# Experts chosen batch by batch, token lists and gathered tiles, and results combined in the last turn

## The diff under test

The first part now also chooses the expert of each token, batch by batch, with twelve small operations on VectorE, an exponential on ScalarE, running counts on GpSimd and two small matmuls (`rank_tokens`). Each expert has a list of token numbers in DRAM with room for all tokens; GpSimd scatters the numbers (4 bytes a token) to it, and SyncE writes each batch's normalised rows to DRAM in their own order. In the second part a table of 14 small operations gives each tile its expert and its place in the lists. A tile's list is read 10 steps before the tile, and GpSimd gathers its rows from DRAM 5 steps before it. The tiles stand at steps 32 to 276 of the second part's 320 instead of 66 to 310. `expert_out` is read back at step 8 of the last turn; the tanh, the combination and the store of the first seven batches are spread over that turn, and the last batch is made ready up to its product with the projected attention, which follows in two halves. Removed functions are in the listing above.

```diff
-FIRST_TURNS = range(-1, B + 1)
+FIRST_TURNS = range(-1, B + 2)
...
-FINISH_AT, STATS2_AT, RSTD2_AT, NORM2_AT = 18, 19, 20, 25
+FINISH_AT, STATS2_AT, RSTD2_AT, RMS_AT, NORM2_AT, ROWS_AT = 18, 19, 20, 21, 25, 27
+
+LOGIT_STEPS, CHOICE_STEPS, EXP_AT, CUM_AT, RANK_AT, PLACE_AT = (36, 37, 38, 39), (0, 1, 8, 9, 10, 11, 12, 13), 1, 2, 7, 12
+CHOICE_OPS = len(LOGIT_STEPS) + len(CHOICE_STEPS)
+ONEHOT_OP, PLACED_OP, SCORE_OP = 5, 8, 11
...
+    if batch(t - 2) and step == RANK_AT:
+        out.append(("rk", t - 2, 0))
...
-FIRST_TILE, LAST_TILE = STEPS + 26, STEPS * B - 10
-FETCH_FROM = 21
-TX, TH, TM, TY = 0, 2, 4, 6
+FIRST_TILE, LAST_TILE = 32, STEPS * (B - 1) - 4
+TABLE_AT, FETCH_FROM = 14, 21
+LIST, GATHER, TX, TH, TM, TY = -10, -5, 0, 2, 4, 6
...
+def y_tanh_step(m):
+
+    return Y_TANH_AT + m * (STEPS - 1 - Y_TANH_AT) // (B * NB - 1)
+
+
+def gates_at(step, after):
+
+    return [b for b in range(B) if y_tanh_step(NB * b + NB - 1) + after == step]
...
-        sorted_rows = nc.dram_tensor("sorted_rows", (TILES * P, ROW), F32, kind="Internal").ap()
+        rows = nc.dram_tensor("rows", (B * T, D), F32, kind="Internal").ap()
+        token_list = nc.dram_tensor("token_list", (LIST_TILES * P, 1), I32, kind="Internal").ap()
...
+        row_out = sg
+        nobody = xn2.rearrange("p n d -> p (n d)")[:, 0:LIST_TILES].bitcast(I32)
...
+                sp.wait_ge(nobody_done, 1)
+                sp.dma_start(token_list.rearrange("(p c) a -> p (c a)", p=P), nobody).then_inc(filled, 16)
+
+            def write_rows(b):
+                wait_for(sp, rows_done, b, NB - 1)
+                sp.dma_start(rows.rearrange("(b n p) d -> b p n d", n=NB, p=P)[b], row_out).then_inc(rows_written, 16)
...
-                if t == 1 and step == 10:
+                if t == 0 and step == 10:
                     fill()
+                if batch(t - 1) and step == ROWS_AT + 1:
+                    write_rows(t - 1)
...
-            def fetch_tile(k):
+            def fetch_weights(k):
 
                 if k >= TRING:
-
                     wait_for(sp, tile_done, k - TRING, 0)
+                expert = sp.value_load(tile_expert[0:1, k:k + 1], min_val=0, max_val=E - 1)
+                sp.dma_start(w_tile[:, k % TRING], experts[:, expert, :]).then_inc(w_tile_in[k % TRING], 16)
+
+            def fetch_list(k):
+
+                if k == 0:
+                    sp.wait_ge(table, TABLE_OPS)
+                    sp.wait_ge(listed, 16 * B * NB)
                 if k >= IN_RING:
                     sp.wait_ge(tile_out_done[k % IN_RING], 16 * (k // IN_RING))
-                expert = sp.value_load(tile_expert[0:1, k:k + 1], min_val=0, max_val=E - 1)
-                sp.dma_start(w_tile[:, k % TRING], experts[:, expert, :]).then_inc(w_tile_in[k % TRING], 16)
-                sp.dma_start(tile_in[:, k % IN_RING], sorted_rows.rearrange("(n p) c -> n p c", p=P)[k])\
-                    .then_inc(tile_in_done[k % IN_RING], 16)
+                row = sp.value_load(tile_row[0:1, k:k + 1], min_val=0, max_val=LIST_TILES - 1)
+                sp.dma_start(tile_tok[:, k % IN_RING:k % IN_RING + 1],
+                             token_list.rearrange("(n p) a -> p n a", p=P)[:, row, :]).then_inc(tile_list_in[k % IN_RING], 16)
+
+            def load_y(b):
+
+                if b == 0:
+                    for i in range(IN_RING):
+                        sp.wait_ge(tile_out_done[i], 16 * len(range(i, TILES, IN_RING)))
+                    wait_for(sp, scores_done, B - 2, STEPS - 1)
+                sp.dma_start(y[b], expert_out.rearrange("(b n p) d -> b p n d", n=NB, p=P)[b]).then_inc(batch_in[b], 16)
+
+            def write_out(b):
+                wait_for(sp, result_done, b, 0)
+                sp.dma_start(out.rearrange("b (n p) d -> b p n d", p=P)[b], x_all[:, b]).then_inc(out_written, 16)
 
             def second_step(t, step):
                 for kind, b, k in second_events(t, step):
                     if kind == "m":
                         max_rows(b, k)
                     if kind == "ty" and b + TRING < TILES:
-                        fetch_tile(b + TRING)
+                        fetch_weights(b + TRING)
                 if batch(t + 2) and STACK_AT <= step < STACK_AT + 12:
                     stack(t + 2, 2 * (step - STACK_AT))
                     stack(t + 2, 2 * (step - STACK_AT) + 1)
-                if t == 1 and step == FETCH_FROM:
-                    sp.wait_ge(route, ROUTE_SCORE)
-                    sp.wait_ge(exp_route, 1)
+                if t == 0 and step == FETCH_FROM:
+                    sp.wait_ge(table, TABLE_OPS)
                     sp.wait_ge(b1_ready, 1)
                     sp.wait_ge(experts_in, 12 * 16)
-                    for i in range(SRING):
-                        sp.wait_ge(sorted_in[i], 16 * B * NB // SRING)
                     for k in range(TRING):
-                        fetch_tile(k)
+                        fetch_weights(k)
+                for k in tiles_at(t, step, LIST):
+                    fetch_list(k)
+                if t == B - 1 and Y_AT <= step < Y_AT + B:
+                    load_y(step - Y_AT)
+                if t == B - 1:
+                    for b in gates_at(step, 4):
+                        write_out(b)
...
+            for b in range(B - 1):
+                if y_tanh_step(NB * b + NB - 1) + 4 >= STEPS:
+                    write_out(b)
+            half = NB // 2
+            for part in range(2):
+                sp.wait_ge(last_done, part + 1)
+                sp.dma_start(out.rearrange("b (n p) d -> b p n d", p=P)[B - 1][:, half * part:half * (part + 1)],
+                             x_all[:, B - 1, half * part:half * (part + 1)]).then_inc(out_written, 16)
+            sp.wait_ge(out_written, 16 * (B + 1))
...
+            def rank_tokens(b):
+
+                bank = take("rk", b, 0)
+                wait_for(pe, cum_step, b, NB - 1)
+                pe.wait_ge(before_done, 3)
+                pe.matmul(bank[:, 0:NB * E], before[:], onehot[:, NB * b:NB * b + NB].rearrange("p n e -> p (n e)"),
+                          start=True, stop=False, skip_group_check=True)
+                last = pe.matmul(bank[:, 0:NB * E], ones[:], cum[:, b % 2].rearrange("p n e -> p (n e)"), start=False,
+                                 stop=True, skip_group_check=True)
+                if b == B - 1:
+                    last = pe.matmul(bank[:, NB * E:NB * E + E], ones[:], cum[:, B % 2, 0], start=False, stop=True,
+                                     skip_group_check=True)
+                last.then_inc(made["rk"].sem, 1)
...
+            def exp_logits(b):
+                wait_for(act, choice, b, 2)
+                nc.scalar.activation(expd[:], shifted[:], ACT.Exp).then_inc(exp_logits_done.sem, 1)
...
+                if t == B - 1:
+                    for m in range(B * NB):
+                        if y_tanh_step(m) == step:
+                            tanh_y(*divmod(m, NB))
+
+            def tanh_y(b, n):
+                if n == 0:
+                    act.wait_ge(batch_in[b], 32)
+                nc.scalar.activation(y_tanh[:, b, n], y[b][:, n], ACT.Tanh, scale=score[:, NB * b + n:NB * b + n + 1])\
+                    .then_inc(y_tanh_done.sem, 1)
...
-                    wait_for(dve, x1_done, b - 1, 0)
+                    dve.wait_ge(rows_written, 16 * b)
...
+            def rows_of(b):
+
+                wait_for(dve, rms_step, b, 4)
+                for i in range(NB):
+                    nc.vector.tensor_scalar(row_out[:, i], x_all[:, b, i], mean_var[:, 1, i, 0:1], rms[:, 4, i:i + 1],
+                                            ALU.subtract, ALU.mult).then_inc(rows_done.sem, 1)
+
+            def choose(b, n):
+
+                if n > 0:
+                    wait_for(dve, choice, b, n - 1)
+                batch_rows = slice(NB * b, NB * b + NB)
+                wide = lambda view: view[:, :, None].to_broadcast([P, NB, E])
+                eighth = eighths[:, None, :].to_broadcast([P, NB, E])
+                if n == 0:
+                    bank = misc_wait(dve, "lg", b, 0)
+                    if b > 0:
+                        wait_for(dve, exp_logits_done, b - 1, 0)
+                    ins = nc.vector.tensor_tensor(logits[:], bank[:, 0:NB * E].rearrange("p (n e) -> p n e", e=E),
+                                                  wide(rms[:, 3]), ALU.mult)
+                elif n == 1:
+                    ins = nc.vector.tensor_reduce(top[:], logits[:], AX.X, ALU.max)
+                elif n == 2:
+                    ins = nc.vector.tensor_tensor(shifted[:], logits[:], wide(top), ALU.subtract)
+                elif n == 3:
+                    dve.wait_ge(eighths_done, 1)
+                    ins = nc.vector.scalar_tensor_tensor(out=pick[:], in0=shifted[:], scalar=0.0, in1=eighth,
+                                                         op0=ALU.is_lt, op1=ALU.add)
+                elif n == 4:
```

(241 more changed lines are left out.)

250 lines of the change are left out of this document (43 added, 207 removed).

## What the kernel has to compute

```python
# layer 1: x = x + attn0(LN(x)) * silu(ffn0(LN(x)))       (first part of the kernel)
xn = layernorm(x)
s = attn1(xn)                      # 16 heads, causal, softmax, @ Wout + bout
# ffn1(xn): one of 8 experts for each token
xr = xn * rsqrt(mean(xn * xn) + 1e-6) * rms_w
scores = softmax(xr @ gate_w.T)    # [b, t, 8]
e, top = argmax(scores), max(scores)
y = (silu(xr @ W1[e] + b1[e]) @ W2[e] + b2[e]) * top
out = x + s * silu(y)
```

## Baseline

| | |
|---|---|
| time, median of 3 runs | 930.84 us (929.48 to 931.06) |
| profiled execution: its own time, its span | 933.6 us, 931.8 us |
| TensorE busy, share of the span | 762.5 us, 82% |
| VectorE | 556.9 us, 60% |
| ScalarE | 467.5 us, 50% |
| GpSimd | 426.9 us, 46% |
| mean granted TensorE clock, of full speed | 0.914 |

### Its profile

How to read it: one execution, slowest core, us unless ns; L and a number is a source line. 1 busy time by engine, 2 the same in 40 slices (tenths; PEclk the granted TensorE clock), 3 DMA queues, 4 the chain that set the end, 5 groups by cost and what they waited for, 6 DMA issues and landing times.

```text
span 931.8 us, 15977 instructions
## 1 busy us (share of the span) xinstructions
PE 762.5 (82%) x5531; PEld 385.9 (41%) x5531; DVE 556.9 (60%) x1335; ACT 467.5 (50%) x912; POOL 426.9 (46%) x601
## 2 busy tenths in 40 slices
PE   3488898999999998788768858989898989888860
PEld 1224343434343443344333425555555555454430
DVE  4234636353535343367879847778887876775326
ACT  1366666666666655511344434555545544554651
POOL 4454444444444344435456843544545353423325
PEclk9689999999999999895778879999999988999975
DMA  3996955555555555326022153252534324222133
GB/s 80 123 156 74 183 69 69 69 69 69 69 68 68 68 70 68 43 99 152 4 40 51 36 131 103 66 119 75 106 124 96 104 69 100 93 96 93 65 91 90
DMA packets 78256, 79.69 MB, mean 86 GB/s; under 512 B 9511, under 2 KB 70929, under 8 KB 78176
## 3 DMA queue, kind: packets, MB, share of 16 engines
q1 hardware_dynamic: 75040, 73.66, 42.2%
q0 software_dynamic: 2272, 4.22, 1.6%
q10 hardware_dynamic: 864, 0.79, 0.8%
HBM read 13.37 MB, written 9.34 MB: 24 GB/s over the span
## 4 chain that ended last, share of the span: by engine, by line
PE 52%; DVE 15%; issue 11%; POOL 9%; ACT 8%; SPq 3%; DMA 1%; ACTq 0%; POOLq 0%; DVEq 0%
PE av_er L771 8%; PE ring_mr_pv L990 6%; PE ring_mr_pv L755 6%; DVE ffn_stack L1573 4%; PE misc L1044 4%; PE misc L1036 4%; PE av_er L971 3%; PE misc L809 3%; PE misc L796 3%; PE ring_mr_pv L949 3%; PE misc L817 2%; PE ring_mr_pv L945 2%; ACT squares_experts L1093 2%; DVE parts_rows L1612 2%; SPq L676 2%
## 5 line engine op out<-in xcount | busy, mean ns | idle before, releaser
L1093 ACT ACTIVATE squares_experts<-ring_mr_pv 128x512 f32<-128x512 f32 x320 | 186.4, 602 | 150.3 <-PE ring_mr_pv L755 147.2
L1197 ACT ACTIVATE q_stack_probs<-av_er 128x512 f32<-128x512 f32 x320 | 174.7, 592 | 90.1 <-PE av_er L971 88.9
L1573 DVE TENSOR_REDUCE ffn_stack<-ring_mr_pv 128x1 f32<-128x512 f32 (+3 forms) x352 | 206.7, 633 | 18.8 <-PE ring_mr_pv L949 16.7
L1748 POOL TENSOR_SCALAR_AFFINE_SELECT squares_experts<-squares_experts 128x640 f32<-128x640 f32 (+2 forms) x192 | 86.6, 483 | 194.0 <-ACT squares_experts L1093 194.0
L755 PE MATMUL ring_mr_pv<-q_stack_probs,k_stack_tiles 96*128 96x512 bf16 (+3 forms) x512 | 118.7, 308 | 11.6 <-DMA q_stack_probs<-parts_rows 11.6
L945 PE MATMUL ring_mr_pv<-mask,ident_b 64*128 64x128 bf16 (+2 forms) x704 | 111.2, 259 | 9.6 <-DVE ffn_stack L1573 8.1
L1845 POOL TENSOR_SCALAR_AFFINE_SELECT q_stack_probs<-q_stack_probs 128x512 f32<-128x512 f32 x128 | 82.7, 672 | 66.2 <-ACT q_stack_probs L1197 65.7
L771 PE MATMUL av_er<-squares_experts,v_ones_stack 128*32 128x512 f32 (+3 forms) x1024 | 98.8, 459 | 6.1 <-POOL squares_experts L1748 6.1
L1870 POOL DMA_INDIRECT expert_out<-sg_tile_out,squares_experts x39 | 39.4, 1011 | 134.4 <-DVE sg_tile_out L1628 132.7
L755 PEld LDWEIGHTS ring_mr_pv<-q_stack_probs,k_stack_tiles 96*128 96x128 bf16 x512 | 42.1, 100 | 118.0 <-ACT squares_experts L1093 52.8
L809 PE MATMUL misc<-xnT_tanh,ffn_stack 128*128 128x512 f32 x96 | 52.3, 626 | 15.7 <-DVE ffn_stack L1298 13.8
(11 more groups left out here) (209 smaller groups left out, 1389.4 us busy)
## 6 DMA issues: line engine op xcount, KB each, us to landing
k_stack_tiles<-squares_experts SPq DMA_DIRECT2D x39, 578.0 KB, 3.3
q_stack_probs<-parts_rows SPq DMA_DIRECT2D x96, 128.0 KB, 4.6
k_stack_tiles<-parts_rows SPq DMA_DIRECT2D x90, 128.0 KB, 6.8
sorted_rows<-nobody SPq DMA_DIRECT2D x1, 2515.5 KB, 21.2
squares_experts<-sorted_rows SPq DMA_DIRECT2D x39, 64.5 KB, 3.1
prep_project<-prep_project SPq DMA_DIRECT2D x36, 64.0 KB
ffn_stack<-prep_project SPq DMA_DIRECT2D x36, 64.0 KB
x_all<-L_attn_hidden_states SPq DMA_DIRECT2D x8, 256.0 KB, 9.4
```

Of the source, the lines that this page charges most:

```text
L1093: nc.scalar.activation(squares[:, c % 2, slot], ring[:, n % RING], ACT.Square)\
L1197: nc.scalar.activation(probs[:, u % 2, group_at(n)].rearrange("p h q -> p (h q)"), er[:, n % ER], ACT.Exp, scale=EXP_SCALE).then_inc(exp_d ...
L1573: nc.vector.tensor_reduce(maxima[:, i, h0:h0 + heads], mr[:, (MB * b + n) % MR, 0:heads * keys].rearrange("p (h k) -> p h k", h=heads), AX ...
L1748: g.affine_select(out=view, in_=view, compare_op=ALU.is_ge, fill=0.0, base=0, pattern=pattern, channel_multiplier=-1).then_inc(masked1.sem, 1)
```

## Measured

Slower: a run takes 5.6% more time than it did.

| | before | after |
|---|---|---|
| time, median of 4 runs | 930.36 us (929.48 to 931.06) | 983.93 us (976.29 to 986.25) |
| ratio to before, 95% interval | | 1.0562 (1.0503 to 1.0621) |
| span of the profiled execution | 931.8 us | 981.4 us (time 983.13 us) |
| mean granted clock | 0.914 | 0.89 |

The kernel became 5.6% slower. Four markers in the two traces cut the span into stages: the first load of the experts' weights on SyncE, which closes the first part; the first exponential of the second part; the end of the last projection; the end of the span.

What follows compares the result with a forecast made beforehand. TensorE was taken to set the pace in both parts, VectorE to be full between them from 430 to 530 us. 930.8 - 20 - 18 + 6 gave about 898 us, put at 896 for the clock, range 880 to 914.

Steps and rivals of the forecast that it cites:

- 20 us gained in the middle: Between the parts, 430 to 560 us: routing arithmetic and row writing leave, tiles begin 34 steps earlier, five filling TensorE; 20 us gained.
- 6 us lost in the first part: First part: routing spread over engines that are not full, TensorE waiting now and then for the ranks; 6 us lost.
- a small gain: Granted clock: it may recover somewhat earlier too, so the sum of about 898 us was put at 896.
- 18 us gained at the end: After the last projection's copy: two halves of one batch remain, about 2 us instead of 20, then the store; 18 gained.
- The last turn cancels: Last turn of the second part: it loses its tiles and takes on the combination, taken to cancel.
- The strongest way to slower: First-part operations hold up VectorE and GpSimd 6 us per batch, gathers delay second-part masks; 48 us lost, 38 gained; slower 0.05.

## Afterwards

### Why the prediction was wrong

The forecast was 896 us, a gain of 35 (its terms add up to 898.8, the rest was for the clock); the time was 983.9, a loss of 54. The main cause of the measured outcome is that GpSimd was given work which TensorE waits for, and that this work was put too close ahead of it. In the second part the lists and the gathers of a tile come too late: moving them earlier, and nothing else, took 33 us off the kernel (983.9 to 950.8), 31.6 of them in the second part, and cut TensorE's waits for gathered rows from 41.2 to 5.7 us. In the first part 24.6 of the 27.1 us that were lost go with GpSimd's thirteen small routing operations per batch: with them left out the first part ended at 413.6 us, with them at 438.2, before the change at 411.1. The five kernels that have them end it at 432.3 to 445.8 us, the two without at 413.6 and 405.1.

- **"20 us gained in the middle, because the routing leaves that stretch and the tiles begin earlier."** This step failed. The first two turns of the second part (up to the end of their second projection), which held the routing and the wait for the first sorted tile, took 149.9 us before, 156.1 after, and 147.1 with lists and gathers earlier. In this order: stretch, its length, busy us (instructions) of TensorE, its weight loads, VectorE, ScalarE and GpSimd, granted clock, DMA share, GB/s:

```profile
443.80:593.70 149.90, 116.33 (x819) 56.33 (x819) 115.27 (x269) 62.11 (x123) 82.90 (x101) 0.82 0.22 58
472.40:628.50 156.10, 124.17 (x913) 64.49 (x914) 105.09 (x207) 65.45 (x133) 74.61 (x91) 0.85 0.24 69
469.60:616.70 147.10, 118.66 (x914) 61.85 (x914) 106.85 (x207) 64.93 (x133) 74.88 (x92) 0.90 0.26 74
```

  VectorE had 10 us less to do there, and TensorE's waits for VectorE's maxima and GpSimd's masks fell from 23.7 to 6.5 us. But TensorE's idle time stayed (33.6 and 31.9 us): waits for tile rows rose from 3.0 to 10.6 us, one for a transfer of stacked rows from 1.2 to 5.9, and five more tiles made it busy for 7.8 us longer. One reading behind the step was wrong as well: from 530 to 560 us TensorE was said to wait for the first sorted tile, but in the kernel before more of that idle time was a wait for a mask, which GpSimd made late, behind its scatters and split operations. That was a sign of what GpSimd's queue would do:

```profile
PE ring_mr_pv L990 <- POOL q_stack_probs L1845: 5.6, 1, 5.6
PE misc L1029 <- DMA squares_experts<-sorted_rows: 3.0, 1, 3.0
```

- **The rest of the second part was given no term.** This is where most was lost. The five turns that follow hold nearly the same matmuls and took 274.2 us before, 312.3 after, 289.9 with lists and gathers earlier:

```profile
593.70:867.90 274.20, 244.71 (x2033) 141.56 (x2032) 206.14 (x393) 145.10 (x297) 121.00 (x147) 0.97 0.35 96
628.50:940.80 312.30, 253.94 (x2006) 144.91 (x2004) 204.90 (x389) 145.51 (x299) 147.96 (x174) 0.91 0.27 81
616.70:906.60 289.90, 250.09 (x2005) 142.92 (x2004) 203.20 (x389) 144.81 (x299) 148.29 (x173) 0.94 0.29 87
```

  The prediction looked at which engine was busy, and not at the lead of the new transfers. Before, a tile's load was issued by SyncE a median of 13.7 us before TensorE took the tile up, and needed nothing computed. After, the list is asked for 13.7 us ahead and the gather is issued 5.0 us ahead, by GpSimd, whose queue also holds the masks and the split operations; the rows land 2.7 us after the issue. In one turn 11.7 us passed from list to gather, and 3.6 from the gather to the matmul that needed it, which had waited 6.57 us. With both moved earlier the gather's lead is 14.1 us.
- **What stays open in the second part.** With lists and gathers early it still took 473.5 us, 11.6 above before: 15.7 more in the five turns, 2.8 less in the two before them and 1.3 less in the last. It is not that tiles moved: the third and fourth turns hold six tiles each before and after, and take 60.8 and 62.3 us instead of 53.5 and 54.5. In the five turns TensorE was idle for 10.3 us longer and busy for 5.4 longer, at a granted clock of 0.94 instead of 0.97, and its waits for GpSimd's masks rose from 1.3 to 11.7 us. With consecutive rows loaded by SyncE in place of gathers these waits were 2.6 us and the five turns took 282.9. So about 7 us hang on the gathers, with the masks as the likely path; the other 8.7 stay open.
- **"6 us lost in the first part, waiting now and then for the ranks."** The step that failed is its size, +27.1. The work that it added up was right: over seven batches GpSimd gained 43 us and VectorE 24, where about 45 and 30 were foretold. The prediction compared busy times, 158.66 of 350 us on GpSimd, and concluded that there was room. There was room on average. The seven batches, before and after:

```profile
76.80:397.60 320.80, 286.61 (x2030) 133.58 (x2026) 144.49 (x467) 198.99 (x363) 144.79 (x253) 0.99 0.60 76
72.90:423.30 350.40, 301.74 (x2054) 141.09 (x2050) 168.63 (x557) 199.06 (x369) 187.91 (x339) 0.95 0.55 68
```

  Of the 29.6 us that they took longer, TensorE was idle for 14.5 and busy for 15.1, with only 24 small matmuls more: near half of the loss is matmuls that ran longer at the lower clock. Of the clock the prediction expected a small gain. In the idle half its waits for masks (the first line before, the second after) and at the rank matmuls (the third, after) grew by 9 us together; the rest is spread over many small waits.

```profile
PE av_er L771 <- POOL squares_experts L1748: 4.5, 2, 3.7
PE av_er L807 <- POOL squares_experts L1799: 7.1, 2, 6.2
PE misc L915 <- issue: 6.4, 6, 1.2
```

  At 401 us two scatters of 1 us stood between the masks, and one wait of TensorE reached 6.2 us, where the longest before was 3.7. The ranks are at most a part: setting them five steps later gave back 6 us, within what runs of the same first part differ by. VectorE's load is not seen to be one: with its 32 row operations left out the first part was no shorter (445.8 us), and with GpSimd's operations left out it was back although VectorE kept its added work (169.2 us busy in the seven batches, 168.6 in the changed kernel). Between 80 and 380 us the clock was granted at 0.95 to 0.97 of 2.4 GHz in the five kernels with GpSimd's operations and at 1.00 and 0.99 in the two without. That the operations cause the loss is shown by leaving them out; by which path they bring the clock down, and which of the three kinds (root mean square, counts, scatters) costs most, was not tried.
- **"18 us gained at the end."** Right in kind, and 22.1 in size. Only two halves of one batch are left behind the last projection, and the span ends 4.0 us after it instead of 26.1. The stretch from the last addition to the end of the span, which the prediction left as it was, shrank too, from 6.1 to 2.3 us.
- **"The last turn cancels."** Right: 36.6 us, 37.8 before.
- **The strongest way to slower, small operations and indirect transfers holding up VectorE and GpSimd for 6 us per batch, and gathers holding back the masks, about 940 us.** It named the right engine, but was given a chance of 0.05. In the first part GpSimd's operations cost 3.5 us per batch and not 6. In the second it had the wrong victim: it is mainly the tile's own rows that come late, while TensorE's waits for masks over the run fell from 12.6 to 4.8 us; they rose, to 16.4, only once the gathers stood earlier.

The stages add up: 27.1 + 1.5 + 43.2 − 22.1 = 49.7 us, against 49.6 between the two spans.

The Trainium skill says in "PSUM — Partial Sum Buffer", section "Engine vs sequencer instructions", that the queues of ScalarE, VectorE and GpSimd are strictly first in, first out, and that matmuls start in program order. The trace agrees: GpSimd's 39.9 us of waiting for lists held up all that stood behind them in its queue, and a tile's missing rows stopped TensorE for 41.2 us although other matmuls followed in its program.

### What to carry to other kernels

When a load becomes a gather, price its whole chain: list, landing, the place of the gather on the queue of the engine that issues it, landing again. Issue each link as far ahead as its buffers allow, then look in the chain of waits for the consumer, not for the engine's share of busy time. An engine at half its time is not free if its queue is in order and feeds the engine that sets the pace: leaving out thirteen operations of 0.2 to 1.0 us per batch gave back 3.5 us per batch here (24.6 us over seven). A loss of this kind need not show as waiting: near half of it was matmuls that ran longer at a lower clock.

### What was not expected of the hardware

A gather or scatter of 128 rows keeps GpSimd busy for 1.04 us whatever the tile, and its rows land 2.7 us (gather) or 3.5 us (scatter of a tile) after its issue, as medians. A power of 512 numbers (128x4) takes as long as that, while the additions and products of 128x4 or 128x8 take 0.2. Groups of GpSimd in the first part of the kernel after (busy us, mean ns | idle before):

```profile
L1844 POOL DMA_INDIRECT token_list<-token,pos x24 | 24.3, 1014 | 7.2 <-issue 5.0 <-DVE pos L1451 2.0 <-DVE esum L1455 0.3
L1823 POOL TENSOR_TENSOR rms<-rms,minus_half 128x4 f32<-128x4 f32 x7 | 7.3, 1044 | 0.6
L1837 POOL TENSOR_TENSOR cum<-cum,onehot 128x8 f32<-128x8 f32 x24 | 4.8, 201 | 0.9
```

In the kernel after, TensorE stopped for 1.05 us at 109.8 us, for a copy of VectorE, and from 110 to 127 us the granted clock was at half, 1.2 GHz, although TensorE was busy for most of that time:

```profile
110.00:115.00 5.00, 3.78 (x9) 1.69 (x9) 1.89 (x7) 2.33 (x5) 0.54 (x2) 0.53 0.46 78
115.00:120.00 5.00, 4.75 (x15) 1.40 (x16) 1.71 (x8) 0.87 (x2) 0.00 (x0) 0.50 0.02 3
120.00:125.00 5.00, 5.00 (x29) 2.29 (x28) 0.57 (x3) 2.07 (x4) 1.36 (x3) 0.50 0.00 0
```

The stop alone does not explain it. Without GpSimd's small operations the same matmul waited for 0.94 us and the next of its kind for 1.23, TensorE was busy for less of the same 5 us (2.85), and the clock stayed at 1.00:

```profile
110.00:115.00 5.00, 2.85 (x14) 1.47 (x14) 3.04 (x10) 3.21 (x6) 1.36 (x3) 1.00 0.87 113
```

What brought the clock down there stays open. The Trainium skill, "TensorE: Matmul & The Clock Gate", Part 1, says that the engine runs throttled by default and that activity releases it. Over 80 to 380 us the rows agree in kind: the clock was 1.00 where TensorE was idle for 33.0 us (without GpSimd's operations) and 0.95 where it was idle for 37.6 (after). The stretch above is not explained by it.

In the run with early gathers VectorE and ScalarE both stood for 4.1 us up to 162.2 us, put down by the trace to a releaser outside the core's engines. VectorE's timeline:

```profile
162.18 0.69 DVE L1347 TENSOR_TENSOR ffn_stack<-misc,ffn_stack 128x512 f32<-128x512 f32 x1 [4.12 <-remote]
```

The runs with plain loads and without VectorE's row operations have the same stop (4.6 and 5.5 us of VectorE); the kernel after has one of 0.8 us. In that stretch a copy kept the DMA engines 50% busy from 158 to 160 us and 88% from 160 to 162, and the queue that carries instructions moved one packet. That both engines waited for their instructions is an argument, and was not shown.
